# Front of a one-core graph network kernel: ScalarE forms the normalized rows, edge columns first; own-row products start among the last transposes, ten half tiles ahead of the counts

## The chip, the cores and the metric

The kernel runs on one core of one Trainium2 chip. Its time is the device time of one execution in microseconds (us), input loads and output stores included. Lower is better.

## The reference

1250 rows of 512 numbers are normalized and cut at zero. A gate scores four experts for each row and keeps two. Each expert has two layers; a layer adds the mean over a row's in-edges, times `Wl`, to the row itself, times `Wr`:

```
h = maximum(layernorm(x), 0)
gates = softmax(h @ gate_W + gate_b);  top_v, top_i = top_k(gates, 2)
def sage_conv(h, W_l, b_l, W_r):
    aggr = segment_sum(h[src], dst, num_segments=n) * inv_deg
    return aggr @ W_l + b_l + h @ W_r
for e in range(4):
    h_e = h
    for l in range(2):
        h_e = relu(sage_conv(h_e, Wl[e, l], bl[e, l], Wr[e, l]))
out = x + sum over the two chosen experts of top_v * h_e
```

There are 40000 edges, sorted by their target.

## The kernel before, in words

The 1250 rows are ten tiles `t` of 128 (the last has 98). Numbers that enter a matmul are held as two float16 parts, a high one and a low one; a product takes three of the four pairs of parts. The program of each engine is written out by hand in one list, and the engines meet in semaphores. No planner is involved. Each engine runs its list in order, so a wait holds up all that stands behind it.

**The front.** The edges come as 64 groups of 625. TensorE turns their targets and sources (L1360 to L1362), and ScalarE copies the turned columns out (L662, `edge_cols`). VectorE takes the statistics of tiles 0 to 5 and 9, ScalarE those of 6 to 8 (L650, L655). ScalarE takes the square roots (L643, in `deviation`), VectorE makes the scales from them (`deviations`, L866 to L872): once for tiles 0 to 5 and once, from `later_rows`, for 6 to 9. Then for each tile: VectorE writes the normalized rows to `zt`, three buffers (`normalize`, L944); ScalarE cuts them at zero into the high part of `y` (`high_parts`, L672); VectorE takes the low part (`low_parts`, L950); TensorE transposes both, eight matmuls (L1387); ScalarE copies them to `hT` (`halves_T`, L677). Among these, VectorE finds the largest weight of the first expert (`w0_max`, L965 to L970), GpSimd spreads it over the partitions (L515), VectorE makes scales (`w0_scales`), ScalarE and VectorE write the high and the low part of `Wr` (`wr_high` L685, `wr_low` L989, which raises `wr_lo`).

**The own-row products.** `h @ Wr` for four experts and ten tiles is 40 tiles, or 80 halves of six matmuls of 512 columns (`r_half`, L1416). Three PSUM buffers hold them, and VectorE takes each one out (`r_out`, L1013, `r_evac`). The first half waits for `wr_lo`. `gates` (L1371) are small matmuls of 8 columns, 80 in all.

**The counts.** For each group `g` of edges VectorE and ScalarE write rows of zeros and ones (`hots`: `hotA` L1106, some `hotB` L1109; `source_rows`: L718 and the rest of `hotB`, L721). TensorE multiplies them, five matmuls (`count`, L1397), and VectorE adds the result into the count matrix `C` (`add_counts`, L1120). VectorE writes the rows for step `g + 3` and then adds step `g`. ScalarE may not start on step `g` before the count of step `g - 4` is done. Ahead of each count TensorE runs the halves that `units_by` gives: six before the gates (`AHEAD`), then 68 spread over the 64 steps, and three more at each of steps 4 and 16. The maximum, scales and `Wr` of experts 1 to 3 are made on VectorE and ScalarE between these steps. When the last count is added, `C_ready` lets all the rest begin.

The width of a count grows from 100 to 480 columns over the 64 steps.

## Time and profile before

| | us |
|---|---|
| Median of 3 runs (607.52 to 608.78) | 608.76 |
| The profiled execution's own time | 606.73 |
| Its span, first to last instruction | 605.0 |
| Busy TensorE / VectorE / ScalarE / GpSimd | 537.8 / 340.4 / 252.0 / 127.6 |

The mean granted clock of TensorE over the span was 0.978 of full speed. The page shows VectorE near full in the slices from 45 to 200 us and ScalarE near full from 100 to 195 us, the stretch of the counts. After it the kernel is mostly TensorE. A busy time is a sum over an engine's instructions; two that follow each other at once overlap by some 0.1 us, so the distance between starts is a little less than the duration shown.

### The profile page before, as it was taken

What the parts mean: (1) busy time and instruction counts of PE and PEld (TensorE: products, weight loads), DVE (VectorE), ACT (ScalarE), POOL (GpSimd) and SP (SyncE); (2) the same over time, 40 slices, a digit from 0 to 9 for tenths busy, and PEclk for the clock granted to TensorE, in tenths of its full rate; (3) what the DMA queues carried; (4) which work ended last, traced back from release to release, by engine and by line L of the source; (5) the groups of instructions that cost most, each with busy time, mean ns of one, the idle gap of its engine ahead of it and who ended that gap; (6) DMA issues with size and microseconds to landing.
All of it is one profiled execution on the core that took longest, in us unless ns stands there. A gap on an engine that the chain in (4) does not pass through costs nothing.

```text
span 605.0 us, 9214 instructions
## 1 busy us (share of the span) xinstructions
PE 537.8 (89%) x2801; PEld 261.3 (43%) x2801; DVE 340.4 (56%) x890; ACT 252.0 (42%) x505; POOL 127.6 (21%) x129
## 2 busy tenths in 40 slices
PE   2459888988999669999989999899999999999991
PEld 2334444544544424444444444344444444444440
DVE  7786998999999616356899867012311101111010
ACT  5749896999999013114433422023111111111110
POOL 2010000100000003750020010434344342433311
PEclk9999998999999879999999999999999999999996
DMA  8835340415121567989964986999999999999941
GB/s 261 264 90 186 115 139 2 139 42 202 64 74 54 134 112 118 154 212 342 358 230 155 317 286 168 173 207 169 176 197 177 170 168 196 179 166 182 170 76 18
DMA packets 138270, 100.47 MB, mean 166 GB/s; under 512 B 112776, under 2 KB 112776, under 8 KB 138144
## 3 DMA queue, kind: packets, MB, share of 16 engines
q1 hardware_dynamic: 125136, 59.89, 45.0%
q0 software_dynamic: 13072, 39.75, 24.3%
q8 instruction: 40, 0.66, 0.4%
q14 instruction: 22, 0.18, 0.1%
HBM read 47.30 MB, written 27.33 MB: 123 GB/s over the span
## 4 chain that ended last, share of the span: by engine, by line
PE 69%; DVE 16%; issue 4%; DMA 4%; ACT 3%; DVEq 1%; POOL 0%; SPq 0%; POOLq 0%
PE ps_a L1591 19%; PE ring L1583 14%; PE ps_z L1416 8%; PE ring L1499 7%; PE ring L1397 5%; PE ring L1545 5%; PE ps_a L1416 4%; PE ps_a L1545 3%; DVE hotA L1106 2%; DVE wmx L1029 2%; DMA W32b<-in_L_gnn_Wr_dram 2%; ACT W L695 1%; DVE W L1049 1%; DVEq L1117 1%; DVE wmx_half L969 1%
## 5 line engine op out<-in xcount | busy, mean ns | idle before, releaser
L1340 DVE SCALAR_TENSOR_TENSOR ahl<-ring,tab,ahl 128x512 f16<-128x512 f32 x23 | 17.3, 750 | 143.4 <-ACT ahl L800 143.4
L718 ACT ACTIVATE zt<-iota,nslo_c 125x128 f16<-125x128 f16 x288 | 90.2, 386 | 11.5 <-PE ring L1397 7.4
L1416 PE MATMUL ps_z<-Wr,hT 128*128 128x512 f16 (+1 forms) x312 | 76.2, 384 | 6.0 <-DVE h L1013 6.0
L1583 PE MATMUL ring<-h,csel 128*128 x360 | 81.0, 379 | 0.0
L1106 DVE TENSOR_SCALAR hotA<-iota,col_c 125x100 f16<-125x100 f16 (+7 forms) x320 | 70.8, 292 | 0.6 <-issue 0.6
L1591 PE MATMUL ps_a<-W,agT 128*128 x276 | 63.3, 379 | 1.6 <-DMA agT<-ahl 1.6
L800 ACT ACTIVATE ahl<-ring,tab 128x512 f16<-128x512 f32 x23 | 15.8, 687 | 114.6 <-PE ring L1583 109.1
L1591 PE MATMUL ps_a<-W,hsel 128*128 x276 | 63.2, 379 | 0.0
L619 POOL DMA_INDIRECT out_dram<-tb,tab x23 | 37.3, 1621 | 116.0 <-ACT tb L786 101.3
L1545 PE MATMUL ring<-W0ab,aT 128*128 128x512 f16 (+1 forms) x264 | 58.1, 379 | 0.0
L1397 PE MATMUL ring<-hotA,hotB 125*128 125x100 f16 (+7 forms) x320 | 49.3, 284 | 6.0 <-DVE hotA L1106 3.0
L1583 PEld LDWEIGHTS ring<-h,csel 128*128 128x128 f16 x360 | 35.3, 98 | 42.5
L1499 PE MATMUL ring<-y,C 128*128 128x512 f16 (+1 forms) x200 | 45.1, 388 | 7.0 <-issue 7.0
L721 ACT ACTIVATE hotB<-zt,ones 125x640 f16<-125x640 f16 x64 | 49.6, 775 | 2.1
L1416 PEld LDWEIGHTS ps_z<-Wr,hT 128*128 128x128 f16 (+1 forms) x312 | 30.5, 100 | 36.7 <-DVE h L1013 6.8
L786 ACT ACTIVATE tb<-tb,tab 128x512 f32<-128x512 f32 x23 | 16.6, 721 | 70.2 <-DVE tb L1333 70.2
L1416 PE MATMUL ps_a<-Wr,hT 128*128 128x512 f16 (+1 forms) x168 | 42.1, 392 | 2.2 <-DVE Wr L989 2.2
L1591 PEld LDWEIGHTS ps_a<-W,agT 128*128 128x128 f16 x276 | 26.7, 97 | 34.7 <-issue 2.1
L1397 PEld LDWEIGHTS ring<-hotA,hotB 125*128 125x128 f16 x320 | 28.5, 98 | 29.9 <-DVE hotA L1106 4.0
L1591 PEld LDWEIGHTS ps_a<-W,hsel 128*128 128x128 f16 x276 | 26.9, 98 | 32.6 <-issue 0.3
L1545 PEld LDWEIGHTS ring<-W0ab,aT 128*128 128x128 f16 (+1 forms) x264 | 26.6, 101 | 29.8
L775 ACT ACTIVATE h<-ring 128x512 f16<-128x512 f32 (+1 forms) x28 | 16.7, 596 | 53.3 <-DVE ring L1307 53.3
(235 smaller groups left out, 637.4 us busy)
## 6 DMA issues: line engine op xcount, KB each, us to landing
W<-in_L_gnn_Wl_dram POOLq DMA_DIRECT2D x10, 1024.0 KB, 6.6
H_dram<-h SPq DMA_DIRECT2D x36, 256.0 KB
W<-in_L_gnn_Wr_dram POOLq DMA_DIRECT2D x6, 1024.0 KB, 8.9
R_dram<-Rout SPq DMA_DIRECT2D x18, 256.0 KB, 2.0
C<-C SPq DMA_DIRECT2D x1, 2925.0 KB, 12.6
CT_dram<-cts SPq DMA_DIRECT2D x1, 2880.0 KB
out_dram<-in_x_dram SPq DMA_DIRECT2D x1, 2500.0 KB, 9.7
xs<-in_x_dram SPq DMA_DIRECT2D x4, 512.0 KB, 5.3
```

Source lines behind the costliest of these rows:

```text
L619: nc.gpsimd.indirect_dma_start(out=out, out_offset=bass.IndirectOffsetOnAxis(ap=tab[:, i, 2:3], axis=0), in_=tb[:, i % 2, :], in_offset=No ...
L718: nc.scalar.activation(absB[:, g % 2, c, :], iota16[0:EP, 0:P], ACT.Abs, bias=nslo_c[:, c, g:g + 1]).then_inc(S["absB_ready"], 1)
L721: nc.scalar.activation(hotB[:, u, 0:n, :], absB[:, g % 2, 0:n, :], ACT.Relu, scale=-1.0, bias=ones32[0:EP, :]).then_inc(S["hotB_ready"], 1)
L775: nc.scalar.activation(h1[0:ROWS[t], e, t, 0, :], l0_ring[k % L0_SLOTS][0:ROWS[t], :], ACT.Relu).then_inc(S["l0_hi"], 1)
L1106: ins = V.tensor_scalar(hotA[:, u, c, 0:width], iota16[0:EP, 0:width], cols[:, c, gi], None, ALU.is_equal)
L1340: V.scalar_tensor_tensor(out=ahl[:, 1, :], in0=ring[i % 2][:], scalar=inv_of[:, i:i + 1], in1=ahl[:, 0, :], op0=ALU.mult, op1=ALU.subtract ...
L1397: mm = T.matmul(ring[u][:, 0:width], hotB[:, u, c, :], hotA[:, u, c, 0:width], start=(start and c == 0), stop=(stop and c == CH - 1))
L1416: mm = T.matmul(ps_r[r % 3][0:ROWS[t], :], hT[:, b, f, t * P:t * P + ROWS[t]], Wr16[:, e % 2, a, f, :], start=(f == 0 and n == 0), stop=(f ...
L1499: return T.matmul(ring[t % SLOTS][0:r, :], M3[0:ROWS[s], s, t * P:t * P + r], y[0:ROWS[s], k, s, :], start=start, stop=stop)
L1545: mm = T.matmul(l0_ring[k % L0_SLOTS][0:r, :], aT[t][:, b, f, 0:r], W0(e)[:, a, f, :], start=(f == 0 and n == 0), stop=(f == FC - 1 and n ...
L1583: mm = T.matmul(total[:], columns[0:ROWS[s], s, :], hrow(s, b), start=False, stop=(s == NT - 1 and b == 1))
L1591: mm = T.matmul(ps_a[i % 2][:], left[:, b, f, :], W1[:, bass.ds(e_i, 1), a, m, f, :].rearrange("p o d -> p (o d)"), start=(first and f == ...
```

## The change

ScalarE copies the edge columns as its first work after the edges are turned, ahead of its row statistics. VectorE's `normalize` is gone: it now also makes a bias (minus the mean times the scale), and ScalarE computes `relu(scale * x + bias)` from `x` twice, as float32 into `zt` and as float16 into `y`; the low part is then their difference. The transposes use two PSUM buffers of `ring` in place of two of `ps_z`, which leaves the buffers of the products free. `w0_max` and the weight scales stand earlier in the list of VectorE, `wr_high` and `wr_low` one tile earlier, `edge_columns` after the low part of tile 8. TensorE runs two halves of the products after the transposes of each of tiles 7, 8 and 9, then all gates, then up to ten halves and the share of step 0 ahead of the first count (`FRONT` = 6 behind the transposes, `AHEAD` = 10 for the spreading). `r_out` of the first three tiles stands among the rows of the first three steps.

```diff
-    AHEAD = 6
+    AHEAD = 10
+    FRONT = 6
...
-        ps_ct = (ps_z[0].ap().bitcast(F16), ps_z[1].ap().bitcast(F16))
+        ps_ct = (ring[0].ap().bitcast(F16), ring[1].ap().bitcast(F16))
... (ScalarE: the three copies of the edge columns stand ahead of its statistics)
             def high_parts(t):
                 r = ROWS[t]
-                act.wait_ge(S["xn_ready"], t + 1)
-                nc.scalar.activation(y[0:r, 0, t, :], zt[0:r, t % 3, :], ACT.Relu).then_inc(S["h16hi_ready"], 1)
+                act.wait_ge(S["norm_ready"], 1 if t < a0 else 2)
+                if t >= 3:
+                    act.wait_ge(S["h16lo_ready"], t - 2)
+                nc.scalar.activation(zt[0:r, t % 3, :], xs[0:r, t, :], ACT.Relu, scale=rs[0:r, 2, t:t + 1],
+                                     bias=rs[0:r, 4, t:t + 1])
+                nc.scalar.activation(y[0:r, 0, t, :], xs[0:r, t, :], ACT.Relu, scale=rs[0:r, 2, t:t + 1],
+                                     bias=rs[0:r, 4, t:t + 1]).then_inc(S["h16hi_ready"], 1)
...
             for t in range(NT):
-                if t + 1 < NT - 1:
+                if t == 2:
+                    deviation(a0, NT, 2)
+                if t + 1 < NT:
                     high_parts(t + 1)
-                if t == 2:
-                    second_rows()
-                halves_T(t)
-                if t == NT - 3:
-                    high_parts(NT - 1)
                 if t == 6:
                     gate_high()
-                if t == 7:
                     wr_high(0)
+                halves_T(t)
...
+                V.scalar_tensor_tensor(out=rs[:, 4, some], in0=mv[:, some, 0], scalar=-1.0, in1=rs[:, 2, some],
+                                       op0=ALU.mult, op1=ALU.mult).then_inc(S["norm_ready"], 1)
... (VectorE: normalize is gone; the low part is a plain subtraction)
+            gate_bound()
             for t in range(NT):
                 low_parts(t)
-                if t == 2:
+                if t == 1:
                     later_rows()
-                if t + 3 < NT:
-                    normalize(t + 3)
-                if t == 5:
+                if t == 3:
                     dve.wait_ge(S["b0bc_in"], 16 * E)
                     w0_max(0)
-                if t == 6:
+                if t == 4:
                     gate_scale()
+                    w0_scales(0)
                 if t == 7:
-                    w0_scales(0)
+                    wr_low(0)
                     gate_low()
-            edge_columns()
-            wr_low(0)
+                if t == 8:
+                    edge_columns()
...
                 for g in range(LEAD):
                     hots(g)
-                r_out(0)
+                    r_out(g)
... (TensorE: halves_T(t) is the transposes of tile t)
+            for t in range(NT):
+                halves_T(t)
+                for j in range(2 * (t - 7), 2 * (t - 6)):
+                    if t >= 7:
+                        r_half(j)
+            pe.wait_ge(S["gw_lo"], 1)
+            for t in range(NT):
+                gates(t)
...
-                    for j in range(units_by(g - 1) if g else AHEAD, units_by(g)):
+                    for j in range(units_by(g - 1) if g else FRONT, units_by(g)):
                         r_half(j)
```

**TensorE, from the first transposes to the first count, before.** L1387 are transposes, L1371 the gates, L1416 products (six matmuls to a half), L1397 a count.

```order
L1387 MATMUL ps_z<-ident_121,y 128x128 x72
L1371 MATMUL ps_a<-gW_136,hT 128x8 x64
L1387 MATMUL ps_z<-ident_121,y 128x98 x8
L1416 MATMUL ps_a<-Wr_57,hT 128x512 x12
L1416 MATMUL ps_z<-Wr_57,hT 128x512 x24
L1371 MATMUL ps_a<-gW_136,hT 128x8 x8
L1371 MATMUL ps_a<-gW_136,hT 98x8 x8
L1428 TENSOR_LOAD flag_i
L1428 ISA x2
L1430 COMPARE_AND_BRANCH
L1416 MATMUL ps_a<-Wr_57,hT 128x512 x6
L1397 MATMUL ring<-hotA,hotB 128x100 x5
```

Seven halves stand ahead of the first count, all behind the last transpose, and 64 of the gates' matmuls stand ahead of them. The same place now (L1380 transposes, L1362 gates, L1404 products, L1386 a count):

```order
L1380 MATMUL ring<-ident_121,y 128x128 x64
L1404 MATMUL ps_a<-Wr_57,hT 128x512 x12
L1380 MATMUL ring<-ident_121,y 128x128 x8
L1404 MATMUL ps_z<-Wr_57,hT 128x512 x12
L1380 MATMUL ring<-ident_121,y 128x98 x8
L1404 MATMUL ps_z<-Wr_57,hT 128x512 x12
L1362 MATMUL ps_a<-gW_136,hT 128x8 x72
L1362 MATMUL ps_a<-gW_136,hT 98x8 x8
...
L1404 MATMUL ps_a<-Wr_57,hT 128x512 x12
L1404 MATMUL ps_z<-Wr_57,hT 128x512 x18
L1386 MATMUL ring<-hotA,hotB 128x100 x5
```

Eleven halves, the transposes of two tiles and all 80 matmuls of the gates now stand between `wr_lo` and the first count.

**ScalarE, from its row statistics to the first copy of a transposed tile, before.** L650 means, L643 square root, L655 squares, L672 a high part, L677 the copy to `hT`, L662 the edge columns.

```order
L650 ACTIVATE unread,neg_mean<-xs 128x512 x2
L643 ACTIVATE rs<-rs 128x6
L650 ACTIVATE unread,neg_mean<-xs 128x512
L655 ACTIVATE unread,sq_dev<-xs,neg_mean 128x512 x3
L672 ACTIVATE y<-zt 128x512 x2
L677 ACTIVATE hT<-ps_z 128x8x128
L672 ACTIVATE y<-zt 128x512
L677 ACTIVATE hT<-ps_z 128x8x128
L672 ACTIVATE y<-zt 128x512
L643 ACTIVATE rs<-rs 128x4
L662 ACTIVATE dst_c<-ring 125x320
L662 ACTIVATE shi_c<-ring 125x320
```

Now, with L642 the edge columns, L656 and L661 the statistics, L649 the square root, L674 and L676 the two results of a tile, L682 the copy:

```order
L642 ACTIVATE dst_c<-ring 125x320
L642 ACTIVATE shi_c<-ring 125x320
L642 ACTIVATE nslo_c<-ring 125x320
L656 ACTIVATE unread,neg_mean<-xs 128x512 x2
L649 ACTIVATE rs<-rs 128x6
L656 ACTIVATE unread,neg_mean<-xs 128x512
L661 ACTIVATE unread,sq_dev<-xs,neg_mean 128x512 x3
L674 ACTIVATE zt<-xs,rs 128x512
L676 ACTIVATE y<-xs,rs 128x512
L674 ACTIVATE zt<-xs,rs 128x512
L676 ACTIVATE y<-xs,rs 128x512
L682 ACTIVATE hT<-ring 128x8x128
```

The edge columns have moved to the head, and each tile takes two results instead of one.

## Rows read from the trace of the kernel before

**Rows 1.** Busy time by stretch: us, then per engine busy us (instructions), clock, DMA.
```profile
55.19:98.50 43.31, 36.62 (x220) 18.55 (x219) 40.95 (x145) 35.65 (x90) 2.29 (x4) 0.96 0.32 108
98.87:198.60 99.73, 94.46 (x512) 49.50 (x511) 99.28 (x329) 96.03 (x242) 3.37 (x5) 1.00 0.24 87
143.00:205.00 62.00, 59.67 (x303) 29.96 (x303) 58.25 (x193) 52.51 (x136) 0.00 (x0) 1.00 0.27 98
```

**Rows 2.** Timeline, 11 to 18 us: start, duration, engine, line, count, [idle before <- releaser].
```profile
11.25 0.41 PE L1362 MATMUL ring<-ident,W 64*125 64x64 f32 x1
...
12.84 0.70 ACT L655 ACTIVATE unread<-xs,neg_mean 128x512 f32<-128x512 f32 x1
...
14.95 1.13 ACT L672 ACTIVATE y<-zt 128x512 f16<-128x512 f32 x2
15.60 0.69 DVE L950 SCALAR_TENSOR_TENSOR y<-zt,y 128x512 f16<-128x512 f32 x1 [0.68 <-ACT y L672]
...
17.48 1.02 ACT L677 ACTIVATE hT<-ps_z 128x1024 f16<-128x1024 f16 x1 [1.40 <-PE ps_z L1387]
```

**Rows 3.** Timeline, 21 to 33 us, ScalarE and VectorE.
```profile
21.04 0.42 ACT L662 ACTIVATE dst_c<-ring 125x320 f32<-125x320 f32 x1
21.17 0.18 DVE L868 RECIPROCAL rs<-rs 128x4 f32<-128x4 f32 x1 [0.27 <-ACT rs L643]
...
21.99 1.04 ACT L677 ACTIVATE hT<-ps_z 128x1024 f16<-128x1024 f16 x1
22.18 0.55 DVE L944 TENSOR_SCALAR zt<-xs,mv,rs 128x512 f32<-128x512 f32 x1
...
27.21 0.68 DVE L965 TENSOR_REDUCE bmax<-b0bc 128x1 f32<-128x512 f32 x1
...
32.39 0.68 DVE L950 SCALAR_TENSOR_TENSOR y<-zt,y 128x512 f16<-128x512 f32 x1
```

**Rows 4.** Timeline, 33 to 46 us: weight scales, `Wr`, first products.
```profile
33.57 0.15 DVE L1063 TENSOR_SCALAR gwmx<-gwmx 128x1 f32<-128x1 f32 x1
...
35.80 0.16 DVE L983 SCALAR_TENSOR_TENSOR sc<-sc 128x1 f32<-128x1 f32 x1
...
37.32 1.99 ACT L685 ACTIVATE Wr<-W,sc 128x2048 f16<-128x2048 f32 x1
...
37.59 1.89 PE L1371 MATMUL ps_a<-gW,hT 128*128 128x8 f16 x64
...
39.96 2.35 DVE L989 SCALAR_TENSOR_TENSOR Wr<-W,sc,Wr 128x2048 f16<-128x2048 f32 x1
...
42.36 3.17 PE L1416 MATMUL ps_a<-Wr,hT 128*128 128x512 f16 x7 [2.21 <-DVE Wr L989]
```

**Rows 5.** Chain of waits, 42 to 56 us: start, duration, what.
```profile
42.36 4.65 PE ps_a L1416 x12
47.01 5.18 PE ps_z L1416 x24
```

**Rows 6.** Timeline, 54 to 56 us: the first count and what waited for it.
```profile
54.03 0.39 PE L1397 MATMUL ring<-hotA,hotB 125*128 125x100 f16 x5
...
55.19 0.26 DVE L1120 TENSOR_TENSOR C<-ring,C 128x100 f32 x1 [5.32 <-PE ring L1397]
```

**Rows 7.** Timeline, 92 to 99 us, at step 16.
```profile
92.06 0.74 DVE L1013 SCALAR_TENSOR_TENSOR h<-ps_z,sc,b0bc 128x512 f32<-128x512 f32 x1
...
92.86 4.22 PE L1416 MATMUL ps_z<-Wr,hT 128*128 128x512 f16 x12 [4.01 <-DVE h L1013]
...
97.77 1.57 ACT L718 ACTIVATE zt<-iota,nslo_c 125x128 f16<-125x128 f16 x5 [4.92 <-PE ring L1397]
98.50 0.37 DVE L1120 TENSOR_TENSOR C<-ring,C 128x200 f32 x1 [1.65 <-PE ring L1397]
```

**Rows 8.** Timeline, 194 to 203 us: the last step on ScalarE and on TensorE.
```profile
194.32 0.72 ACT L721 ACTIVATE hotB<-zt,ones 125x512 f16<-125x512 f16 x1
...
201.49 1.18 PE L1397 MATMUL ring<-hotA,hotB 125*128 125x480 f16 x5
```

More of the change, by code:

```diff
@@ L176, in sage_moe_kernel @@
         sq_dev = early("sq_dev", [P, NT], F32)
-        rs = early("rs", [P, 4, NT], F32)
+        rs = early("rs", [P, 5, NT], F32)
         gW = early("gW", [P, FC, E], F32)
@@ L637, in _ @@
             nc.scalar.activation(slo_f, slo_i.bitcast(I32), ACT.Copy).then_inc(S["edges_cast"], 1)
+            act.wait_ge(S["edges_T"], 1)
+            for k, col in enumerate((dst_c[:], shi_c[:], nslo_c[:])):
+                nc.scalar.activation(col, ring[k][0:EP, 0:CH * G].rearrange("p (c g) -> p c g", c=CH), ACT.Copy,
+                                     scale=-1.0 if k == 2 else 1.0).then_inc(S["edge_cols"], 1)
             a0 = ACT_TILES[0]
@@ L656, in _ @@
                                      accum_out=sq_dev[0:r, t:t + 1]).then_inc(S["dev_ready"], 1)
-            def second_rows():
-                deviation(a0, NT, 2)
-                act.wait_ge(S["edges_T"], 1)
-                for k, col in enumerate((dst_c[:], shi_c[:], nslo_c[:])):
-                    nc.scalar.activation(col, ring[k][0:EP, 0:CH * G].rearrange("p (c g) -> p c g", c=CH), ACT.Copy,
-                                         scale=-1.0 if k == 2 else 1.0).then_inc(S["edge_cols"], 1)
             def gate_high():
@@ L949, in low_parts @@
                 dve.wait_ge(S["h16hi_ready"], t + 1)
-                V.scalar_tensor_tensor(out=y[0:r, 1, t, :], in0=zt[0:r, t % 3, :], scalar=0.0,
-                                       in1=y[0:r, 0, t, :], op0=ALU.max, op1=ALU.subtract
-                                       ).then_inc(S["h16lo_ready"], 1)
+                V.tensor_tensor(y[0:r, 1, t, :], zt[0:r, t % 3, :], y[0:r, 0, t, :], ALU.subtract
+                                ).then_inc(S["h16lo_ready"], 1)
             def power(i_top, s_at, inv_at, e, mask_at):
@@ L1143, in _ @@
                     add_counts(g)
-                    for r in range(tiles_by(g - 1) if g else 1, tiles_by(g)):
+                    for r in range(tiles_by(g - 1) if g else LEAD, tiles_by(g)):
                         r_out(r)
@@ L1378, in _, with halves_T @@
             pe.wait_ge(S["ident16_ready"], 1)
-            for t in range(NT):
+            pe.wait_ge(S["edge_cols"], 3)
+            def halves_T(t):
                 r = ROWS[t]
@@ L1389, in _ @@
                 mm.then_inc(S["hT_ps"], 1)
-                if t == NT - 2:
-                    pe.wait_ge(S["gw_lo"], 1)
-                    for k in range(NT - 2):
-                        gates(k)
             def count(u, start, stop, width=AW):
@@ L1408, in r_half @@
                         pe.wait_ge(S["wr_lo"], e + 1)
-                    if r in (1, 2):
-                        pe.wait_ge(S["hT_ready"], NT - 2 + r)
+                    if e == 0:
+                        pe.wait_ge(S["hT_ready"], t + 1)
                     if r >= 3:
@@ L1420, in r_half @@
                     mm.then_inc(S["r_full"], 1)
-            for j in range(AHEAD):
-                r_half(j)
-            gates(NT - 2)
-            gates(NT - 1)
+            for t in range(NT):
[6 more added lines that the diff above has]
+                gates(t)
             pe.wait_ge(S["flag_ready"], 1)
@@ L1449, in _ @@
                     count(0, False, True).then_inc(S["slow_counted"], 1)
-                for j in range(AHEAD, UNITS):
+                for j in range(FRONT, UNITS):
                     r_half(j)
```

13 lines of the change are left out of this document (1 added, 12 removed).

## Prediction

> **What bounds the kernel now.** I read the busy time by stretch first, then the timeline of the front, then the chain of waits and the places where an engine sat idle. After the last count everything hangs on `C_ready`, so a change in the front is worth what it moves that moment, no more.
>
> In the stretch of the counts three engines are close to full [rows 1]. From 55 to 98 us VectorE is busy 40.95 of 43.31 us and TensorE 36.62. From 99 to 199 us VectorE is busy 99.28 of 99.73 us and ScalarE 96.03. From 143 us TensorE is full too: 59.67 of 62 us, and the missing 2.3 us lie behind its last count, which ends at 202.67 [rows 1, 8]. So VectorE sets the pace from the first count to about 143 us, and TensorE from there. In the front nobody is full: VectorE waits 5.32 us for the first count, which starts at 54.03 [rows 6], and TensorE waited for `Wr` until 42.36 [rows 4].
>
> The question is therefore when the first count starts, because the 64 steps behind it carry nearly the same work on VectorE as before, and how much of a delay there the later steps give back.
>
> **The front, step by step.** ScalarE. The turned edges are there at 11.25 + 0.41 = 11.66. The three copies take 0.95 (21.04 to 21.99) [rows 2, 3], so they end near 12.7. Then come three means, a root and three squares. The squares step by (14.95 - 12.84) / 3 = 0.70; with that for all six it is 4.2, and the first pair of results starts at 16.9, where the first high part started at 14.95 [rows 2].
>
> One high part without column operands lasts 0.62, and two take 1.13, so they step by 0.51. A square, which has one column operand, steps by 0.70 with its readout and lasts 0.70 itself, 0.08 more than 0.62 [rows 2]. No row has both a scale and a bias column. Bounds are 0.51 and 0.79 a step. I take 0.62 + 2 * 0.08 - 0.11 overlap = 0.68, near the square, and 1.4 for the pair (bounds 1.0 and 1.6).
>
> The Trainium skill (ScalarE: Activation LUTs, What ACT_TABLE_LOAD costs) gives 186 ns plus 0.833 ns per element, 93 ns for each column operand and 93 ns of overlap; by it the pair is an estimated 1.41, and the sum is unchanged.
>
> From the start of a low part to the start of the copy of its transposes it is 17.48 - 15.60 = 1.88 [rows 2]. A copy steps by 1.02 - 0.10 = 0.92. The pair of tile 0 ends at 18.3, its copy starts at 20.2 and ends at 21.1; the pair of tile 2 ends at 22.5, the copy of tile 1 at 23.4. Only there does the second square root stand. VectorE, done with its statistics, waits behind it, and the low part of tile 2 waits too. The chain from root to scales is 22.18 - 21.17 = 1.01 [rows 3] and has one link more, some 0.2 behind the root and 0.1 for the new bias: the low part of tile 2 starts at 24.8.
>
> VectorE. Two low parts (0.6 each) to 26.0; the maximum of the first expert 32.39 - 27.21 = 5.2 [rows 3] to 31.2; a low part to 31.8; the scales 2.4 with a low part among them, so 1.8 (33.57 to 35.96) [rows 4], to 33.6. The low part of tile 5 starts there, its copy at 35.5. ScalarE ends that copy at 36.4, the pair of tile 7 at 37.8, the gate's high part at 38.0 and `wr_high`, 1.99 [rows 4], at 40.0. `wr_low` and the first half behind it: 42.36 - 39.96 = 2.4 [rows 4]. The first half starts at 42.4, the very moment at which it starts now. The 5 us taken off VectorE (ten instructions of 0.55 [rows 3]) are paid by ScalarE with 10 * (1.4 - 0.5) = 9, and the chain goes through both.
>
> That last price has a rule behind it. For relu, add and mul the Trainium skill (ScalarE: Activation LUTs, Rules for kernel authors) sends work to VectorE and not to ScalarE; by that rule this part loses. The rows agree in direction.
>
> TensorE. Now 42.36 to 54.03 is 11.7 for seven halves and 16 gate matmuls. After: eleven halves, of which the first two take 4.65 and nine take 5.18 / 4 = 1.295 each [rows 5], together 16.3; the transposes of tiles 8 and 9, at most 17.48 - (15.60 + 0.69) = 1.2 each [rows 2], of which I take 1.9 for both; 80 gate matmuls at 1.89 / 64 [rows 4], 2.4. The sum is 20.6, and the first count starts at 42.4 + 20.6 = 63.0: **9.0 later** than 54.03 [rows 6]. Ahead of the halves the gates had lain in TensorE's wait and cost nothing; now they lie on the path. VectorE has written its rows for four steps and taken out three tiles by about 56 and then waits 8 us, since LEAD allows no more. ScalarE starts its rows when the last transposes are through, near 53, instead of 45, and has four steps ready by 62: hidden, but with only 1 us to spare.
>
> **What is given back.** Of 40 `r_out`, three instead of one now stand ahead of the first count. Counting `units_by` through the steps, step by step the numbers behind it are the same up to 14; one is saved by step 16 and one near the end, 0.7 each [rows 7].
>
> At step 16 TensorE runs extra halves and now waits 4.01 for an `r_out`. Then twelve matmuls take 4.22 instead of 2.59, and VectorE idles 1.65 and ScalarE 4.92 behind that count [rows 5, 7]. After the change only one half, not two, stands behind that `r_out`: the count is earlier by at least 2.1 (six matmuls at the slow pace), less 0.7 because of the order of r_out and count. VectorE's idle 1.65 can go, with the 0.7 of the tile saved. So after step 16 the delay is between 9.0 - 1.4 = 7.6 (TensorE still late) and 9.0 - 2.35 = 6.7 (VectorE alone).
>
> From 143 us, which is step 37 by the count of its instructions, TensorE is full [rows 1]. There 28 halves are left now (80 - 52), and 26 after (80 - 54): 2.6 given back. What remains is 4.1 to 5.0. **Forecast: 4.5 us slower.** The profiled execution takes 606.73, so 611.2 on its own count. The median of the runs shown is 608.76, 2.0 above that execution; on that footing I predict 613.3.
>
> Other edits cost nothing I can see. Moving the transposes to `ring` frees the product buffers; the counts use `ring` only after the last copy, near 52.5, 10 us before the first count. `edge_columns` and the checks end near 48.4 on VectorE, and are covered by the same wait for the first count. GpSimd and SyncE have the same lists; the loads of expert 1 start after `wr_lo` as before and have 15 us.
>
> **Rivals.**
>
> Faster: ScalarE never waits in the front, and its pairs are at the low bound. Then `wr_high` ends after 16.9 + 8 * 1.0 + 6 * 0.92 + 2.3 = 32.7, the first half starts at 35.1, the count at 55.7, 1.7 late, and with 4.5 given back it is 2.8 faster: 606.0. The point is a first half before 36.7. For it: ScalarE has waits of its own in the front now, and products would fill them. Against it: VectorE's 5.2 for the maximum stands ahead of the low parts of tiles 4 and 5, and the root ahead of tile 2, so ScalarE must wait twice. Chance 0.09.
>
> No change: pairs at the low bound (first half 1.2 earlier) and TensorE at full pace from its first half (4.65 becomes 2.59, 2.1 less); the first count is 5.7 late. At step 16 the wait is shorter, since TensorE has one more half to do ahead of it, and everything up to VectorE's own work is given back, 2.35 + 2.6. Left: 0.8, so 609.6. For it: transposes keep TensorE a little busier. Against it: between the transposes of tile 7 and the first half there are again some 2.5 us of nothing, and the slow start followed 2.21 us of it [rows 4]. On pace after a pause the Trainium skill (TensorE: Matmul & The Clock Gate, What's actually happening) says that a gate drops an idle array to 1.2 GHz; here the first seven matmuls take 3.17 us together and later ones 0.216 each [rows 4, 5]. Chance 0.12.
>
> Slower still: ScalarE paces the counts. It is full from 97.77 on, and its last rows are ready at 195.04, 6.5 ahead of the count at 201.49 [rows 8]. If that lead is used up between steps 24 and 60, the two halves saved give nothing, and the delay stays at 7.6: 616.4. For it: 96.03 of 99.73 [rows 1] and a start 8 us late. Against it: the lead grows by itself in the wide counts. Chance 0.13.
>
> The change may also not do what it says: `wr_lo` at 42.4 is later than the time at which tiles 8 and 9 could be transposed, so the products would delay the last transposes and not fill gaps among them. That is part of my forecast.
>
> **How the numbers follow.** Forecast 0.66, faster rival 0.09, no change 0.12, slower still 0.13. The forecast's own range is 2.5 to 6 slower, 611.3 to 614.8. Down to 609.8 and up to 616.2 it takes in most of two rivals. About 0.2%, 1.2 us, is what a measurement of this kernel can tell from no change. Faster by more 0.10; within 0.11; slower by more 0.79.
>
> **What would show it.** The first high part near 18.3 and pairs of 1.4; VectorE idle until the second root near 23.5; the first half at 42.4; the first count at 63 with VectorE idle about 8 us before it; after step 16 a delay of 7; `C_ready` at 209 to 210 instead of 205. I am wrong if the first half starts before 39, or if the delay shrinks by more than 5 between the first count and the last.

## The result, and the profile after

| | before | after |
|---|---|---|
| Median of 4 runs of each, us | 608.31 (607.52 to 608.78) | 618.04 (617.86 to 620.13) |
| Ratio, 95% interval | | 1.0159 (1.013 to 1.0189) |
| The profiled execution's own time / its span | 606.73 / 605.0 | 618.1 / 616.4 |
| First count / last add into `C` / `ones_row`, behind the branch | 54.03 / 203.43 / 204.74 | 62.41 / 212.35 / 215.36 |

The change is 9.7 us slower. I had said 4.5 slower and 616.2 at most, so the sign is right and the size is not.

The front, in the timeline of the kernel after (start, duration, engine, line, count, idle before and its releaser). `L674` and `L676` are a tile's two results, `L649` the root, `L685` has become `L690` and `L989` `L985`; `L1111` is the add into `C` and `L1009` `r_out`.

```profile
16.77 0.81 ACT L674 ACTIVATE zt<-xs,rs 128x512 f32<-128x512 f32 x1
17.47 0.81 ACT L676 ACTIVATE y<-xs,rs 128x512 f16<-128x512 f32 x1
18.18 0.81 ACT L674 ACTIVATE zt<-xs,rs 128x512 f32<-128x512 f32 x1
...
23.43 0.20 ACT L649 ACTIVATE rs<-rs 128x4 f32<-128x4 f32 x1
...
37.78 1.99 ACT L690 ACTIVATE Wr<-W,sc 128x2048 f16<-128x2048 f32 x1
39.81 2.35 DVE L985 SCALAR_TENSOR_TENSOR Wr<-W,sc,Wr 128x2048 f16<-128x2048 f32 x1 [1.40 <-ACT Wr L690]
42.22 5.08 PE L1404 MATMUL ps_a<-Wr,hT 128*128 128x512 f16 x12 [2.71 <-DVE Wr L985]
...
47.59 2.75 PE L1404 MATMUL ps_z<-Wr,hT 128*128 128x512 f16 x12
...
53.12 2.33 PE L1362 MATMUL ps_a<-gW,hT 128*128 128x8 f16 x80
...
62.41 0.39 PE L1386 MATMUL ring<-hotA,hotB 125*128 125x100 f16 x5
...
63.57 0.26 DVE L1111 TENSOR_TENSOR C<-ring,C 128x100 f32 x1 [8.57 <-PE ring L1386]
```

It answers to [rows 2 to 6]. The first pair starts at 16.77, its two results 0.70 apart (1.41 for both). The first half starts at 42.22 where it started at 42.36; the twelve matmuls behind the transposes of tile 7 take 5.08, the twelve behind those of tile 8 take 2.75. All 80 gate matmuls lie on the path. The first count is 8.4 later, and VectorE waits 8.57 for it instead of 5.32.

At step 7 stands what I had not forecast:

```profile
76.24 2.00 ACT L690 ACTIVATE Wr<-W,sc 128x2048 f16<-128x2048 f32 x1 [0.53 <-DVE sc L979]
...
81.37 2.34 DVE L985 SCALAR_TENSOR_TENSOR Wr<-W,sc,Wr 128x2048 f16<-128x2048 f32 x1
...
83.77 2.74 PE L1404 MATMUL ps_z<-Wr,hT 128*128 128x512 f16 x6 [5.40 <-DVE Wr L985]
...
87.68 0.26 DVE L1111 TENSOR_TENSOR C<-ring,C 128x100 f32 x1 [2.74 <-PE ring L1386]
...
89.84 0.30 DVE L1111 TENSOR_TENSOR C<-ring,C 128x140 f32 x1 [0.90 <-PE ring L1386]
```

The half at 83.77 is the first of expert 1. It waits 5.40 us for `wr_low` of expert 1, then runs at half pace (2.74 instead of 1.46), and VectorE stands idle 2.74 and 0.90 behind it. Set against before step by step, the adds are 8.38 late at step 0, 8.53 at step 6, 11.35 at step 7, 12.65 at step 14.

The same two instructions in the timeline of the kernel before, 72 to 97 us:

```profile
72.84 2.34 DVE L989 SCALAR_TENSOR_TENSOR Wr<-W,sc,Wr 128x2048 f16<-128x2048 f32 x1
...
76.79 1.46 PE L1416 MATMUL ps_z<-Wr,hT 128*128 128x512 f16 x6
```

There `wr_low` of expert 1 was over at 75.2 and its first half came at 76.8: no wait, but only 1.6 us of room.

Step 16 and the stretch behind it, which answer to [rows 7] and [rows 1]:

```profile
105.50 1.47 PE L1404 MATMUL ps_z<-Wr,hT 128*128 128x512 f16 x6 [1.32 <-DVE h L1009]
...
107.44 1.57 ACT L720 ACTIVATE zt<-iota,nslo_c 125x128 f16<-125x128 f16 x5 [1.25 <-PE ring L1386]
...
152.79 1.43 PE L1386 MATMUL ring<-hotA,hotB 125*128 125x300 f16 x5 [2.07 <-DVE hotB L1100]
154.02 2.53 PE L1404 MATMUL ps_a<-Wr,hT 128*128 128x512 f16 x6
```

At step 16 TensorE waits 1.32 instead of 4.01 and does not fall to half pace; VectorE has no idle time there, and the adds are 10.25 late. At 152.79 TensorE has waited 2.07 for VectorE and then a count takes 1.43 and a half 2.53, where the next count takes 0.80. Counted in starts of counts, it loses 1.65 there, from 9.86 late at step 37 to 11.51 at step 38. The kernel before has nearly the same wait ahead of the same count, but not the loss:

```profile
142.93 0.81 PE L1397 MATMUL ring<-hotA,hotB 125*128 125x300 f16 x5 [2.28 <-DVE hotB L1109]
143.58 1.46 PE L1416 MATMUL ps_z<-Wr,hT 128*128 128x512 f16 x6
```

The granted clock is 0.73 from 150 to 156 us of the changed kernel, and 1.00 from 139 to 145 us of the kernel before. Two halves saved at steps 47 and 63 give back 1.29 each, and the last count and add come 8.9 late.

The last add and what follows it; `ones_row` is the first work behind the branch that closes the counts:

```profile
212.35 0.66 DVE L1111 TENSOR_TENSOR C<-ring,C 128x480 f32 x1 [1.65 <-PE ring L1386]
212.92 0.74 DVE L1009 SCALAR_TENSOR_TENSOR Rout<-ps_a,sc,b0bc 98x512 f32<-98x512 f32 x1
...
215.36 0.17 DVE L1168 MEMSET ones_row<- 1x128 f32 x1 [1.70 <-issue]
```

Before:

```profile
203.43 0.66 DVE L1120 TENSOR_TENSOR C<-ring,C 128x480 f32 x1 [2.29 <-PE ring L1397]
204.00 0.74 DVE L1013 SCALAR_TENSOR_TENSOR Rout<-ps_a,sc,b0bc 98x512 f32<-98x512 f32 x1
204.74 0.17 DVE L1177 MEMSET ones_row<- 1x128 f32 x1
```

VectorE now waits 1.70 us for nothing that a semaphore shows, so `C_ready` is 10.6 late. From `ones_row` to the end it is 401.0 us after and 400.3 before.

The sum in us: 8.4 from the front, 4.25 from step 0 to step 14 (4.1 of it behind step 6), -2.4 at step 16, -0.4 to step 37, 1.65 there, -2.6 for the two halves, which makes 8.9; then 1.7 and 0.8. That is 11.4, and the two spans differ by 11.4.

### The profile page after: what moved, and what is told of

Read it like the earlier page. It is cut to its first block, busy times and chain, and to the rows that moved or that the text cites. A ratio compares the mean times of both kernels' runs of the same rounds, so it can differ in the third digit from the quotient of the medians.

```text
span 616.4 us, 9229 instructions
## 1 busy us (share of the span) xinstructions
PE 539.4 (88%) x2801; PEld 261.4 (42%) x2801; DVE 335.2 (54%) x882; ACT 260.8 (42%) x515; POOL 128.1 (21%) x129
## 4 chain that ended last, share of the span: by engine, by line
PE 67%; DVE 17%; issue 5%; ACT 4%; DMA 4%; DVEq 1%; POOL 0%; SPq 0%; POOLq 0%
PE ps_a L1583 19%; PE ring L1575 14%; PE ring L1491 7%; PE ps_z L1404 7%; PE ring L1537 5%; PE ring L1386 5%; PE ps_a L1404 4%; DVE hotA L1097 3%; PE ps_a L1537 3%; DVE wmx L1025 2%; DMA W32b<-in_L_gnn_Wr_dram 2%; DVE wmx_half L965 1%; ACT W L700 1%; DVE W L1045 1%; DVE wmx_half L962 1%
## 5 line engine op out<-in xcount | busy, mean ns | idle before, releaser
L1404 PE MATMUL ps_z<-Wr,hT 128*128 128x512 f16 (+1 forms) x312 | 76.7, 386 | 7.4 <-DVE Wr L985 5.4
L802 ACT ACTIVATE ahl<-ring,tab 128x512 f16<-128x512 f32 x23 | 15.8, 687 | 114.5 <-PE ring L1575 109.2
L1386 PE MATMUL ring<-hotA,hotB 125*128 125x100 f16 (+7 forms) x320 | 49.9, 287 | 5.8 <-DVE hotB L1100 3.3
L1404 PE MATMUL ps_a<-Wr,hT 128*128 128x512 f16 (+1 forms) x168 | 43.8, 403 | 5.4 <-DVE Wr L985 2.7
L1404 PEld LDWEIGHTS ps_z<-Wr,hT 128*128 128x128 f16 (+1 forms) x312 | 30.6, 101 | 38.2 <-DVE Wr L985 5.6
L1386 PEld LDWEIGHTS ring<-hotA,hotB 125*128 125x128 f16 x320 | 28.7, 99 | 29.8 <-DVE hotB L1100 5.5
## 6 DMA issues: line engine op xcount, KB each, us to landing
out_dram<-in_x_dram SPq DMA_DIRECT2D x1, 2500.0 KB, 10.8
```

The source lines that it names most:

```text
L1386: mm = T.matmul(ring[u][:, 0:width], hotB[:, u, c, :], hotA[:, u, c, 0:width], start=(start and c == 0), stop=(stop and c == CH - 1))
L1404: mm = T.matmul(ps_r[r % 3][0:ROWS[t], :], hT[:, b, f, t * P:t * P + ROWS[t]], Wr16[:, e % 2, a, f, :], start=(f == 0 and n == 0), stop=(f ...
```

## The experiments

Theory A throughout: the wait for `Wr` of expert 1 is the missed term, because ten halves ahead bring expert 1's first half to step 7 instead of step 11, while `wr_low` of expert 1 stayed in step 7, between the adds of steps 6 and 7. Theory B of each run is its rival. In each batch the kernel before ran on the same chip; its medians were 609.59, 608.88, 609.68 and 609.66 us in the four batches. "Early" below means that the maximum of expert 1 stands in VectorE's wait for the first count, and its scales and the two parts of `Wr` at steps 2 and 4 instead of 4 to 7.

**1. The changed kernel with six halves ahead.**

```diff
-    AHEAD = 10
+    AHEAD = 6
```

> The changed kernel with AHEAD back at 6: seven halves instead of eleven ahead of the first count, and the spreading of the kernel before. All else is as changed. Theory A (the four halves ahead cost twice: 5.2 us on the path to the first count, and 4.1 us at step 7, because the first half of expert 1 now comes at step 7, where its Wr is only being written): the first count starts at 57.2 instead of 62.4, there is no wait for Wr of expert 1, and the last add starts 3 us later than in the kernel before, near 206.5. Time 611 to 613 (before 608.3, changed 618.0). Rival B (the delay comes from the front on ScalarE and VectorE and not from the order of the halves): the first count moves by 5.2, but VectorE is the bound and has its rows late anyhow; last add above 209, time 615 or more.

611.91 us median, ratio 1.0024 (0.9996 to 1.0053). First count 57.48, 3.45 later than before; at step 7 nothing waits for `Wr`; last add 206.88, 3.45 later. That is as theory A had it (57.2, 206.5 and 611 to 613). Four halves fewer ahead of the count are worth 4.9 us there, 5.5 at the last add and 6.1 between the medians. This run even has a loss that the changed kernel has not: the halves behind the gates ran slowly.

```profile
55.60:60.00 4.40, 4.40 (x22) 2.05 (x21) 1.12 (x3) 4.33 (x13) 0.00 (x0) 0.62 0.94 345
```

That is the busy time by stretch of this run (columns as in [rows 1]); the granted clock is 0.62, and 1.00 in the same stretch of the changed kernel.

**2. The changed kernel with expert 1 early.**

```diff
-                    if g in (7, 19, 34):
-                        wr_low(1 + (7, 19, 34).index(g))
+                    if g in (4, 19, 34):
+                        wr_low(1 + (4, 19, 34).index(g))
...
+                    if g == 0:
+                        w0_max(1)
... (w0_scales(1) and wr_high(1) at step 2; the maximum of expert 1 is gone from steps 1 and 2)
```

> The changed kernel with the maximum of expert 1 taken by VectorE while it waits for the first count, its scales at step 2 instead of 4, wr_high after step 2 instead of 5 and wr_low at step 4 instead of 7. The ten halves ahead stay. Theory A (the wait for Wr of expert 1 at step 7 costs 4.1 us, and 8.6 us of VectorE are idle before the first count): the first count stays at 62.4, the wait at step 7 is gone, VectorE's 5.2 us for the maximum lie in its wait, and the delay against the kernel before falls from 8.4 at the first count to about 3 at step 3 and to 0 or less at the end: last add 199 to 204, time 604 to 609. Rival B (ScalarE, full from 107 us on, takes over as the bound as soon as VectorE is relieved): the gain stops at ScalarE's own 142 us of rows, last add 204 to 207, time 609 to 612. Rival C (the wait for Wr only hid another wait): last add above 210.

609.33 us, ratio 0.9998 (0.9975 to 1.0021). The timeline of this run: the first add, `wr_low` of expert 1, and the half that starts expert 1 with the count behind it:

```profile
64.70 0.26 DVE L1111 TENSOR_TENSOR C<-ring,C 128x100 f32 x1 [5.07 <-PE ring L1388]
...
71.92 2.34 DVE L985 SCALAR_TENSOR_TENSOR Wr<-W,sc,Wr 128x2048 f16<-128x2048 f32 x1
...
77.25 1.46 PE L1406 MATMUL ps_z<-Wr,hT 128*128 128x512 f16 x6
78.54 0.39 PE L1388 MATMUL ring<-hotA,hotB 125*128 125x100 f16 x5
```

`wr_low` is over at 74.3, three us ahead of expert 1's first half at 77.25, which now neither waits nor runs slowly. The adds are 6.99 late at step 6 (9.5 at the first count, less the part of the maximum that lay in the wait), 4.33 at step 7, 1.69 at step 16 and 0.80 early at the last. So with the work on expert 1 moved, the whole 9.5 us of the first count are given back. The last add, 202.63, lies where theory A had it (199 to 204) and not where B (204 to 207) or C (above 210) had it. The median does not: 609.33 is just over A's 609, because behind the last add 3.7 us more go by than before, 1.85 of them the gap in front of `ones_row`. The first count was to stay at 62.4 and came at 63.54, since the twelve matmuls behind the gates took 4.44 instead of 2.75 here. The run also does two things at once: it takes the wait away and fills VectorE's idle time. Runs 5, 8 and 9 take them apart.

**3. The gates off the path.**

```diff
-                    wr_low(0)
                     gate_low()
+                    wr_low(0)
...
+                if t == 7:
... (the wait for gw_lo)
+                    for k in range(7):
+                        gates(k)
... (the gates of tiles 7 to 9 stay where all gates were)
```

> The changed kernel with the gate's low part ahead of wr_low on VectorE, and the gates of tiles 0 to 6 on TensorE between the transposes of tile 7 and the first half, where TensorE waits 2.7 us for Wr. Theory A (the gates cost what they last, 2.3 us, on the path to the first count, of which seven tenths can lie in the wait): first count 1.6 earlier than 62.4, at 60.8; the first half 0 to 0.2 later than 42.2; if TensorE is then not idle ahead of its first half the first twelve matmuls may go at 0.216 us each instead of 0.42, which takes 2 us more. Time 614 to 616.5. Rival B (VectorE's rows are the bound, the first count matters not): below 0.5 us of gain, 617.5 or more.

617.95 us, ratio 1.015 (1.0097 to 1.0204). The first count comes at 59.99, 2.4 earlier than in the changed kernel, and the first half waits less.

```profile
42.10 4.19 PE L1404 MATMUL ps_a<-Wr,hT 128*128 128x512 f16 x12 [1.10 <-DVE Wr L985]
...
59.99 0.39 PE L1386 MATMUL ring<-hotA,hotB 125*128 125x100 f16 x5
...
81.35 2.74 PE L1404 MATMUL ps_z<-Wr,hT 128*128 128x512 f16 x6 [5.40 <-DVE Wr L985]
```

The wait for expert 1 is the same 5.40 to the hundredth, because it lies in VectorE's own order and not in the start. The last add is 7.04 late instead of 8.92. In the profiled span it is 1.6 faster than after (614.8), in the medians 0.1. The gates' 2.3 us are on the path to the first count, more of them than the 1.6 that was expected; but of what was gained there little reached the end, and the median lies in rival B's range (617.5 or more) and not in A's (614 to 616.5).

**4. Eight small MEMSETs on VectorE, in its wait for the first count.**

```diff
+                    if g == 0:
+                        for k in (2, 3, 4, 5, 8, 9, 10, 11):
+                            V.memset(done_mark[:, k:k + 1], 0.0)
```

> The changed kernel with eight memsets of one column on VectorE, put where it waits 8.6 us for the first count, so that its list has as many instructions as before. Theory A (the 1.7 us without a releaser that VectorE loses in the changed kernel between its last r_out and the memset behind the branch come from where the code behind the branch lies in its list): that gap goes from 1.7 to 0.1 and the time falls by 1.7 to 616.3. Rival B (the gap comes from something that VectorE waits for there): the gap stays and the time is 618.0 +- 0.5.

620.78 us, ratio 1.0189 (1.0138 to 1.0241). The gap behind the branch is gone:

```profile
215.30 0.66 DVE L1111 TENSOR_TENSOR C<-ring,C 128x480 f32 x1 [1.66 <-PE ring L1389]
215.87 0.74 DVE L1009 SCALAR_TENSOR_TENSOR Rout<-ps_a,sc,b0bc 98x512 f32<-98x512 f32 x1
216.61 0.17 DVE L1171 MEMSET ones_row<- 1x128 f32 x1
```

Eight instructions that cost nothing themselves took away 1.70 us, so that gap depends on how many instructions stand ahead of the branch in VectorE's list. I read it as a fetch of code; no run shows the fetch itself. That much of theory A is right. The time is in neither range (616.3, and 618.0 +- 0.5); it is 2.7 slower than the changed kernel. This time the twelve matmuls behind the gates took 4.37 instead of 2.75 (granted clock 0.62 from 55.6 to 60 us), the wait for `Wr` set the adds back by 5.2 up to step 14 instead of 4.25, and from `ones_row` to the first product of the aggregation it took 1.8 longer (14.3 instead of 12.5).

**5. The kernel before with only the products' order changed.**

```diff
-    AHEAD = 6
+    AHEAD = 10
...
                 for g in range(LEAD):
                     hots(g)
-                r_out(0)
+                    r_out(g)
... (the r_out of the steps begin behind these three)
```

> The kernel before, its front as it was, with AHEAD = 10 and the r_out of the first three tiles among the rows of the first three steps, as in the change. Theory A (the order of the halves costs by itself, whatever front stands ahead of it): the first count moves from 54.0 to 59.2 (four halves of 1.3), TensorE then waits some 4 us or more for Wr of expert 1 at step 7, the delay there is 8 to 10, some 2.5 come back at step 16 and 2.6 in the last steps: last add 4 to 6 late, 613 to 615 against 608.3. Rival B (the wait at step 7 needs the new front): no wait at step 7, last add 1 to 2 late, 609 to 611.

621.86 us, ratio 1.0232 (1.0182 to 1.0282), where 613 to 615 was expected. Up to the last add it goes as theory A says. Its timeline, and the last add:

```profile
60.06 0.39 PE L1397 MATMUL ring<-hotA,hotB 125*128 125x100 f16 x5
...
78.86 2.35 DVE L989 SCALAR_TENSOR_TENSOR Wr<-W,sc,Wr 128x2048 f16<-128x2048 f32 x1
81.27 2.74 PE L1416 MATMUL ps_z<-Wr,hT 128*128 128x512 f16 x6 [5.47 <-DVE Wr L989]
...
209.25 0.66 DVE L1120 TENSOR_TENSOR C<-ring,C 128x480 f32 x1 [0.82 <-DVE C L1120]
...
212.26 1.28 PE L1460 MATMUL ps_z<-ones,C 128*128 128x1 f16 x42 [4.16 <-issue]
217.65 2.27 PE L1460 MATMUL ps_z<-ones,C 128*128 128x1 f16 x58 [4.12 <-issue]
231.21 6.66 PE L1499 MATMUL ring<-y,C 128*128 128x512 f16 x20 [11.29 <-issue]
```

The count is 6.0 late and the wait for `Wr` is there without any of the new front, so it belongs to `AHEAD`. The last add is 5.8 late. The other 9 us of the span's 15.0 lie behind the last add, where TensorE idles 4.16, 4.12 and 11.29. Before, the three pieces were 2.42, 1.40 and 7.02. (The first piece of each holds the wait for VectorE's `C_ready`; the view puts it down to VectorE before and to "issue" here.) Runs 9 and 12 are about that.

**6 and 7. All four edits on the changed kernel, with six and with ten halves ahead** (expert 1 early, gates off the path, eight MEMSETs).

```diff
+                    if g == 0:
+                        w0_max(1)
+                        for k in (2, 3, 4, 5, 8, 9, 10, 11):
+                            V.memset(done_mark[:, k:k + 1], 0.0)
... (scales, wr_high, wr_low of expert 1 and the gates as in runs 2 and 3; AHEAD = 6 or 10)
```

> The changed kernel with AHEAD at 6, expert 1 early, the gates of tiles 0 to 6 in the wait for Wr, and the eight memsets that close the gap behind the branch. Theory A (the counts are bound by VectorE's own work from the moment its rows begin, 3.1 us later than in the kernel before, and with the maximum of expert 1 in the wait it no longer idles): first count near 55.5, last add 0 to 2 us before that of the kernel before, 605.5 to 608.5. Rival B (ScalarE is the bound once VectorE is relieved, and starts its rows 6 us later): last add 2 or more us later, 610 or more.

> The same with AHEAD at 10. The first count stands near 60.0 (as with the gates hidden alone), VectorE has its maximum of expert 1 done by 60.3. Theory A (four halves ahead are worth 2.6 us at the end once the wait for Wr is gone): last add 2 to 4 us before that of the kernel before, 604 to 606.5, faster than with AHEAD at 6. Rival B (ScalarE's rows, full from 60 on, bind): last add within 1 us of the kernel before, 607 to 609, and no better than with AHEAD at 6.

With six: 606.57 us, ratio 0.9959 (0.9933 to 0.9985), first count 1.6 late, last add 2.56 early. With ten: 608.53 us, ratio 0.9995 (0.9972 to 1.0018), first count 7.0 late, last add 1.30 early. Six came out as theory A had it. I had expected ten to be the better one, at 604 to 606.5; its time lies in rival B's range (607 to 609), but not by B's mechanism, since TensorE waits for VectorE in the counts and not for ScalarE. What ten has and six has not is the slow pace behind the count of step 37, which costs 1.7. The profiled execution of run 6, at 604.35, is the fastest of its ten.

**8. The kernel before with expert 1 early, and nothing else.**

```diff
-                    if g in (1, 13, 26):
+                    if g in (13, 26):
                         w0_max_first(1 + (1, 13, 26).index(g))
...
                         hots(g + LEAD)
+                    if g == 0:
+                        w0_max(1)
                     add_counts(g)
... (w0_scales(1) at 2, not 4; wr_high(1) at 2, not 5; wr_low(1) at 4, not 7)
```

> The kernel before with nothing changed but expert 1: its maximum while VectorE waits 5.3 us for the first count, scales at step 2, wr_high after step 2, wr_low at step 4. Theory A (VectorE's work bounds the counts, and its wait for the first count can be filled): the first add up to 2 us later, because the weights of expert 1 land only at 51 to 52, but 5.2 us come off steps 1 and 2; last add about 3 us earlier than 203.4, 604 to 606. Rival B (ScalarE binds from step 24 on): last add 0 to 1 us earlier, 607 to 608.5.

606.11 us, ratio 0.9939 (0.9917 to 0.9962). First count 0.35 late, last add 201.10, 2.33 early. That is what filling VectorE's 5.32 us idle is worth alone: less than 5.32, since the first add comes 2.98 late. It is near theory A (3 earlier, 604 to 606) and not B. If it is worth as much in the changed kernel, then of the 9.7 us by which the last add of run 2 is ahead of the changed kernel's some 2.3 are this filling, and the other 7.4 the wait taken away together with what the later steps give back once nothing waits. That split is worked out, not measured.

**9. The same with ten halves ahead. 10. The same with the eight MEMSETs. 11. The same with seven halves ahead.**

```diff
-    AHEAD = 6
+    AHEAD = 10                     (run 9, with r_out as in run 5; run 11 has 7)
...
+                        for k in (2, 3, 4, 5, 8, 9, 10, 11):          (run 10)
+                            V.memset(done_mark[:, k:k + 1], 0.0)
```

> The kernel before with expert 1's maximum, scales and Wr early (as in the run where that alone was changed) and with ten halves instead of six ahead, r_out of three tiles in the lead. Theory A (the products' order costs only the wait for Wr of expert 1 and the later first count; the 8 us that TensorE idled behind C_ready in the run with AHEAD = 10 alone belong to that one list or execution): first count 5 to 6 us later than before, no wait for Wr at step 7, last add within 2 us of before's 203.43, TensorE idle 'issue' 6 to 8 us ahead of its first aggregation product, time 606 to 611. Theory B (the order of the products itself makes the fetch behind the branch dear): again 11 us and more of 'issue' there, time 613 to 618.

> The kernel before with expert 1 early and eight small MEMSETs on VectorE in its wait for the first count. Theory A (a longer VectorE list only shifts where its fetch behind the branch falls; before has no gap there): within 1.5 us of the run without the memsets, 604.5 to 608. Theory B (the length of VectorE's list also sets TensorE's issue gaps behind C_ready, as in the padded version of the changed kernel, 10.6 us instead of 8.6): 2 us slower or more, 608 to 611.

> The kernel before with expert 1 early and AHEAD = 7. Theory A (each half ahead of the first count delays it by 1.3 us, and TensorE, full at the end, gets it back): first count about 1.3 later than with six ahead, last add within 0.7 us of it, time 605 to 607.5. Theory B (VectorE's pace decides all, nothing comes back): 1.3 us slower, 607.5 to 609.

| | median, us | ratio (interval) | first count | last add | against before |
|---|---|---|---|---|---|
| 9, ten ahead | 615.88 | 1.0107 (1.0065 to 1.0149) | 59.20 | 199.00 | 4.43 early |
| 10, MEMSETs | 603.74 | 0.9906 (0.9874 to 0.9937) | 54.51 | 198.46 | 4.97 early |
| 11, seven ahead | 607.30 | 0.9967 (0.994 to 0.9994) | 56.35 | 204.84 | 1.41 late |

Run 9 shows what ten halves ahead do when nothing waits for `Wr`: the first count is 5.2 late and the last add 4.4 early, 2.1 earlier than in run 8. With the kernel before and runs 5 and 8 this makes a square of four: ten halves ahead put the last add 5.82 later where expert 1 stays where it was, and 2.10 earlier where expert 1 is early. Between first add and step 14 the adds of run 5 fall back by 4.5 more, those of run 9 catch up by 5.1. So the order of the products is not bad in itself; it is bad with the old place of expert 1. But the stretch behind `C_ready` was slow again (theory B):

```profile
202.12 1.27 PE L1462 MATMUL ps_z<-ones,C 128*128 128x1 f16 x42 [4.39 <-issue]
209.55 2.27 PE L1462 MATMUL ps_z<-ones,C 128*128 128x1 f16 x58 [6.16 <-issue]
221.88 7.09 PE L1501 MATMUL ring<-y,C 128*128 128x512 f16 x20 [10.06 <-issue]
```

The DMA view of the same run, 199 to 222 us: packets, and two loads with KB and us to landing.

```profile
DMA packets 2331, 2.71 MB, mean 118 GB/s; under 512 B 1738, under 2 KB 1738, under 8 KB 2326
...
W32b<-in_L_gnn_Wl_dram POOLq DMA_DIRECT2D x1, 1024.0 KB, 16.8
W32b<-in_L_gnn_Wr_dram POOLq DMA_DIRECT2D x1, 1024.0 KB, 21.9
```

The loads take 16.8 and 21.9 us; before they took 7.3 and 12.1. Run 5 has the same (15.8 and 21.1), and no other run: in all others they took 6.7 to 8.9 and 10.8 to 12.5. The same view has two queues of the kind "instruction" (q8 with four packets and 0.07 MB, q14 with one). If they bring TensorE's code, it would be late when all DMA is slow; whose code they bring, and that it came late, no view shows.

Run 10 is the fastest kernel of the study, ratio 0.9906, and faster than either theory had it (604.5 at least). Neither it nor run 8 has a gap in front of `ones_row`, and 2.1 of the 2.6 us by which it leads run 8 at the last add are there by step 4, so why it is faster is open; the intervals of the two ratios overlap. Run 11's time fits theory A (605 to 607.5), its last add does not: it comes 3.7 behind run 8's instead of within 0.7. The slow pace behind the count of step 37 is there again (adds 0.33 early and counts 1.41 late at step 38), and it stays late to the end. Its profiled execution, at 611.13, is the slowest of its twelve.

**12. Run 9 with the eight MEMSETs of run 10** (the kernel before, ten halves ahead, expert 1 early).

> The kernel before with expert 1 early, ten halves ahead, and eight small MEMSETs on VectorE in its wait for the first count. In the run without them the last add started at 199.00, 4.4 us earlier than before's, but TensorE idled 4.39 + 6.16 + 10.06 us behind C_ready and the loads of 1 MB there took 16.8 and 21.9 us instead of 7 and 11 to 14. Theory A (where VectorE's list stands at the branch, which shows as the 0.23 us 'issue' ahead of ones_row, decides whether that stretch runs slowly, so a longer list takes it away): idles of about 2 + 7, loads of 7 to 14 us, span 600 to 603, time 601 to 605. Theory B (it is the order of the products on TensorE, or its own list, that does it): idles as in that run, 612 to 617, ratio 1.007 to 1.015.

607.32 us, ratio 0.9967 (0.9946 to 0.9988). Last add 199.28, 4.15 early.

```profile
202.28 1.27 PE L1464 MATMUL ps_z<-ones,C 128*128 128x1 f16 x42 [4.19 <-issue]
206.74 2.27 PE L1464 MATMUL ps_z<-ones,C 128*128 128x1 f16 x58 [3.19 <-issue]
215.35 7.46 PE L1503 MATMUL ring<-y,C 128*128 128x512 f16 x20 [6.34 <-issue]
```

Its DMA view, 201 to 214 us:

```profile
W32b<-in_L_gnn_Wl_dram POOLq DMA_DIRECT2D x1, 1024.0 KB, 7.8
W32b<-in_L_gnn_Wr_dram POOLq DMA_DIRECT2D x1, 1024.0 KB, 11.2
```

The loads are quick again and 6.9 of the 20.6 us of idle time are gone, with the same list on TensorE. So eight instructions on VectorE are worth 8.6 us between the medians of runs 9 and 12 (1.0107 and 0.9967 of before on their own chips). Neither theory as written holds: the DMA is normal as A says, but TensorE still idles 13.7 us, 2.9 more than the 10.8 of the three pieces before, and 607.32 lies in neither range. From `ones_row` to the first product of the aggregation it is 12.3 us before, 21.3 in run 9 and 14.8 here. Why the loads are slow in one and quick in the other is open; no run here changed the loads themselves.

## Why the prediction missed

**The front: right.** First pair 16.9 forecast, 16.77 measured; pair 1.4, measured 1.41 as the Trainium skill (ScalarE: Activation LUTs, What ACT_TABLE_LOAD costs) has it too; root near 23.5 forecast, 23.43 measured; `wr_high` over at 40.0 forecast, 39.77 measured; first half 42.4, 42.22. The last number hardly moved although 5 us left VectorE, for the reason given: ScalarE paid 9, and VectorE and ScalarE wait for each other. The slow start of the first halves stayed too: 5.08 for twelve matmuls against 4.65.

**The first count: right.** 63.0 forecast, 62.41 measured. VectorE idles 8.57; 8 was said.

**The failed step.** "Counting `units_by` through the steps, step by step the numbers behind it are the same up to 14" is true, and I stopped there. The number of halves per step is the same, but which halves they are is not: each index comes four steps earlier. Half 20 (counted from 0) is the first that reads expert 1's `Wr`. By the formula it moves from step 11 to step 7 (13 + 8 = 21 halves by the end of step 7 now; before, 9 + 12 = 21 by the end of step 11). VectorE makes the low part of `Wr` of expert 1 at the head of its step 7, before that step's add, in both kernels; before, that was four steps early, and in time 1.6 us, since TensorE runs ahead of VectorE's adds there. The term is 4.1 us (8.53 to 12.65), and it was in no case of the sum. Runs 1, 2, 5 and 9 show it: it is there with ten halves ahead under either front, and gone with six halves or with expert 1 early. The prediction gave the loads of expert 1 their 15 us of room, but did not ask when the first product reads what is made from them.

**Step 16: right, a little over the top of its range.** 1.4 to 2.35 given back was forecast, 2.40 measured; TensorE waits 1.32 instead of 4.01.

**The stretch from 143 us: half right.** Two halves saved gave 2.6 as forecast. The other half is the pace. Behind the wait for VectorE's rows at step 37 TensorE ran one count and one half at half pace, 1.65 lost; the sum had nothing there. The wait itself is not new: it is 2.07 in the changed kernel and 2.28 before. The rule of the Trainium skill that the prediction used (TensorE: Matmul & The Clock Gate, What's actually happening), a gate that drops an idle array to 1.2 GHz, agrees with the granted clock of 0.73 from 150 to 156 us. But the length of the pause does not decide it here: pauses at this place of 1.97 (run 7), 2.07 (changed), 2.29 (run 3) and 2.51 (runs 4 and 11) were followed by the slow pace, and pauses of 1.86 (run 9), 2.18 (run 6), 2.28 (before) and 2.30 (run 5) were not. What does decide it is open.

**Behind the last add: missed.** 1.7 us in front of `ones_row` and 0.8 after it; the prediction had no term behind `C_ready`. Run 4 shows what the 1.7 hang on: the number of VectorE's instructions. That fits what the Trainium skill says (Runtime: NRT & Kernel Launch, Instruction fetch mechanics): code is fetched in sequence in blocks of 16 KiB, and a taken branch out of the blocks at hand waits for a DMA fetch. No trace here shows the fetch. A change in the number of VectorE's instructions can move the time by 1.7 or more, and a range should hold that.

**The rivals.** Faster needed a first half before 36.7; it was at 42.22. No change needed TensorE at full pace from the first half; it was not. Slower still came nearest in time, 616.4, but not by its mechanism: ScalarE was never waited for. It was ready for each count, and the wait was for `Wr`.

**The sum again.** The forecast of 4.5 was 9.0 less 1.9 less 2.6. Against it the trace has -0.6 for the first count, 4.25 for the wait, -0.5 at step 16, -0.4 to step 37, 1.65 there, 1.7 and 0.8 behind the last add: 6.9 more, which is the 11.4 between the two spans. The medians differ by 9.7. The other 1.7 is spread between executions: the profiled one of before, 606.73, lies 1.6 under its median of 608.31, and before's executions range over 5 to 7 us in the later batches.

## What to carry to other kernels

When work is started earlier by a count (so many pieces ahead), every piece behind it comes earlier too. List for each piece what it reads and who makes it, and move the producers by as many steps. How many steps early a producer stands says little: four steps were 1.6 us here. Here one such list edit on the kernel before, made in a wait that was there anyway, gave 0.6% (ratio 0.9939), and the same with eight idle instructions more 0.9% (0.9906; the intervals overlap, so what the eight add is not shown); ten halves ahead without it cost 2.3% (1.0232), of which more than half lay behind the last add. Of an engine moved off one path, price what the other engine pays: 5 us taken from VectorE bought 0.14 us of first half.

## What the runs showed of the hardware

- **Idle time that no semaphore shows, behind one branch.** I read it as the fetch of code. On VectorE, in front of `ones_row`, it goes with the number of its instructions: 1.70 to 1.85 us in the four kernels whose page counts 882 of them (changed, runs 1 to 3), and none, or 0.25 at most (runs 5 and 9), in all that have 890 or 898. One engine's list changes another's: TensorE's idle pieces there add up to 20.6 in run 9 and 13.7 in run 12, whose TensorE lists are the same, and to 10.8 before.
- **The clock behind small matmuls.** After 80 gate matmuls of 8 columns the following twelve of 512 took 2.75 at a granted clock of 1.00 in the changed kernel, and 4.37 at 0.62 in run 4 and 4.44 at 0.63 in run 2, both with the same TensorE list. A gap of some 0.49 stands before all three. The clock at that place is thus not fixed by TensorE's order alone; in between its two levels (1.2 and 2.4 GHz) a mean of 0.62 means mostly the low one.
- **The clock behind a pause.** With pauses of 1.86 to 2.51 us ahead of the same count, the pace fell in five kernels and stayed full in four, among them one with 2.30.
- **Two column operands on ScalarE.** `relu(scale * x + bias)` with both from columns takes 0.81 for 512 elements, 0.70 apart, and nothing extra for writing float32 rather than float16.
